# A third bank for transposed scores, one bank for maxima and outputs, and earlier weighted sums in attention steps

## What was changed

Transposed scores now take turns in three banks (0, 1 and 5) by a table, as the scores already did. Bank 5 had held the transposed maxima; they now go to bank 6, which they share with the transposes of the outputs and the output projection, and each user of it waits for the one before. The maxima are transposed at place 5, where it was place 3. The weighted sums stand at places 1, 3, 5 and 7, where it was 3, 5, 7 and 9. Each of their first three key tiles waits for its own masked probabilities, where the first had waited for all of them. ScalarE takes the sums at place 8, where it was after the last place. The transposes to channels move to place 8 of step 1, and the output projection, which had been at place 8 of step 1, to place 2 of step 2. In a pair of banks with two products each, the second product of the scores now comes ahead of that of the transposed scores, and so does its signal.

```diff
-        MAX_AT = 3
+
+        ST_USES = (2, 0, 1, 2, 1, 0, 1, 2, 0, 1)
+        ST_SINCE = [next(d for d in range(1, BANKS) if ST_USES[(k - d) % BANKS] == ST_USES[k]) for k in range(BANKS)]
+        ST_FREE = max(ST_SINCE)
+
+        SUMS_AT, MAX_AT, TOKENS_AT, CHANNELS_AT, OUTPUT_AT = (1, 3, 5, 7), 5, (1, 1, 7, 1), 8, 2
...
-            st, sm, pv, t0, t1 = bank[0:2], (bank[2], bank[3], bank[7]), bank[4], bank[5], bank[6]
+            st, sm, pv, t1 = (bank[0], bank[1], bank[5]), (bank[2], bank[3], bank[7]), bank[4], bank[6]
...
-                pe.wait_ge(st_taken, SEQ_BANKS * (2 * half + par) + BANKS * t + k + 1)
+                n = SEQ_BANKS * (2 * half + par) + BANKS * t + k
+                pe.wait_ge(st_taken, n + 1 + ST_FREE - ST_SINCE[k])
...
-                st_more, s_more = next(here_products, None), next(ahead_products, None)
+                s_more = next(ahead_products, None)
+                st_more = next(here_products, None)
+                (s_more or s_last).then_inc(s_psum, 1)
                 (st_more or st_last).then_inc(st_psum, 1)
-                (s_more or s_last).then_inc(s_psum, 1)
-
-            def max_transpose(half, par, t):
-                step = STEPS * (2 * half + par) + t
+
+            def max_transpose(half, par, t, out_of=None):
+
+                step = step_of(half, par, t)
                 pe.wait_ge(max_split, step + 3)
                 pe.wait_ge(max_sb, step)
+                if out_of is not None and exists(*out_of):
+                    oh, op, ot = out_of
+                    pe.wait_ge(out_taken, 6 * (2 * oh + op) + ot + (1 if ot == 0 else 2))
                 settled(pe)
-                nc.tensor.transpose(t0[0:MAX_N, 0:P // 2].bitcast(BF16),
+                nc.tensor.transpose(t1[0:MAX_N, 0:P // 2].bitcast(BF16),
                                     max_parts[:, t % 2].rearrange("p a n -> p (a n)"), ident_bf[:]).then_inc(max_psum, 1)

             def weighted(half, par, t, j):

+                w = 2 * half + par
+                pe.wait_ge(causal, 8 * (STEPS * w + t) + (5, 6, 8, 8)[j])
                 if j == 0:
-                    w = 2 * half + par
-                    pe.wait_ge(causal, 8 * (STEPS * w + t) + 8)
...
-                behind, out_of = moved(half, par, t, -1), moved(half, par, t, -2)
+                behind, out_of, done = (moved(half, par, t, -n) for n in (1, 2, 3))
                 for k in range(BANKS):
                     ahead = scores_ahead(half, par, t, k)
                     if exists(*here) and exists(*ahead):
@@ -553,17 +567,23 @@
                         st_bank(*here, k)
                     elif exists(*ahead):
                         s_bank(*ahead)
-                    if k == (3 if t == 2 else 1) and exists(*out_of):
+                    if t == 2 and k == OUTPUT_AT and exists(*done):
+                        pe.wait_ge(max_sb, step_of(*here) + 1)
+                        output(*done[:2])
+                    if k == MAX_AT and exists(*newest):
+                        max_transpose(*newest, out_of)
+                    if k == TOKENS_AT[t] and exists(*out_of):
+                        if t != 2:
+                            if exists(*here):
+                                pe.wait_ge(max_sb, step_of(*here) + 1)
+                        elif exists(*newest):
+                            pe.wait_ge(max_sb, step_of(*newest) + 1)
                         to_tokens(*out_of)
-                    if k == MAX_AT and exists(*newest):
-                        max_transpose(*newest)
-                    if k in (3, 5, 7, 9) and exists(*behind):
-                        weighted(*behind, k // 2 - 1)
-                    if t == 1 and exists(*out_of):
-                        if k == 5:
-                            to_channels(*out_of[:2])
-                        elif k == 8:
-                            output(*out_of[:2])
+                    if t == 1 and k == CHANNELS_AT and exists(*out_of):
+                        pe.wait_ge(max_sb, step_of(*newest) + 1)
+                        to_channels(*out_of[:2])
+                    if k in SUMS_AT and exists(*behind):
+                        weighted(*behind, SUMS_AT.index(k))
...
+                    pe.wait_ge(qk_taken, 2 * B + 1)
                     for m in range(MAX_STEP):
                         max_transpose(0, 0, m)
-            pe.wait_ge(qk_taken, 2 * B + 1)
...
-            st, pv, t0, t1 = bank[0:2], bank[4], bank[5], bank[6]
+            st, pv, t1 = (bank[0], bank[1], bank[5]), bank[4], bank[6]
...
-                nc.scalar.activation(prob[t % 2][:, k * T:(k + 1) * T], st[k % 2][:, :], ACT.Exp,
+                nc.scalar.activation(prob[t % 2][:, k * T:(k + 1) * T], st[ST_USES[k]][:, :], ACT.Exp,
...
-                nc.scalar.copy(max_t[:], t0[0:MAX_N, 0:P // 2].bitcast(BF16)).then_inc(max_sb, 1)
+                nc.scalar.copy(max_t[:], t1[0:MAX_N, 0:P // 2].bitcast(BF16)).then_inc(max_sb, 1)
...
-                    if k == MAX_AT + 1 and exists(*newest):
+                    if k == MAX_AT - 1 and exists(*newest):
                         take_max(*newest)
-                    if k == 7 and t == 1 and exists(*out_of):
+                    if k == CHANNELS_AT and t == 1 and exists(*out_of):
                         take_channels(*out_of[:2])
-                    if k == 7 and beside:
+                    if k == SUMS_AT[-1] + 1 and exists(*behind):
+                        take_weighted(*behind)
+                    if k == BANKS - 1 and beside:
                         beside()
-                if exists(*behind):
-                    take_weighted(*behind)
-
-            act.sem_inc(st_taken, 2)
+
+            act.sem_inc(st_taken, ST_FREE)
...
-                    if k == 0 and t == 2 and exists(*done):
-                        add_output(*done[:2])
                     ahead = scores_ahead(half, par, t, k)
                     if exists(*ahead):
                         maxima(*ahead)
-                    if k == 1 and exists(*out_of):
+                    if k == OUTPUT_AT and t == 2 and exists(*done):
+                        add_output(*done[:2])
+                    if k == TOKENS_AT[t] and exists(*out_of):
                         normalised(*out_of)
...
```

More of the change, by code:

```diff
@@ L204, in exists, with step_of @@
             return not isinstance(half, int) or 0 <= 2 * half + par < B
+        def step_of(half, par, t):
+            return STEPS * (2 * half + par) + t
         def row_tile(t):
@@ L461, in st_products @@
                     h, rows = HG * (t % 2) + 2 * pair + hh, slice(row_tile(t), row_tile(t) + TILE)
-                    yield nc.tensor.matmul(st[k % 2][:, col:col + width], kst[par][rows, h, j * P:(j + 1) * P],
+                    yield nc.tensor.matmul(st[ST_USES[k]][:, col:col + width], kst[par][rows, h, j * P:(j + 1) * P],
                                            qst[par][rows, h, j * P:T], start=True, stop=True)
@@ L604, in _ @@
             slot(B // 2, 0, 0)
-            pe.wait_ge(st_taken, SEQ_BANKS * B + 2)
+            pe.wait_ge(st_taken, SEQ_BANKS * B + ST_FREE)
             pe.wait_ge(max_sb, STEPS * B)
@@ L1165, in select @@
                     banks = prob[t % 2][:, 5 * pair * T:(5 * pair + 5) * T]
-                    first = SEQ_BANKS * (2 * half + par) + BANKS * t + 5 * pair + 2
+                    first = SEQ_BANKS * (2 * half + par) + BANKS * t + 5 * pair + ST_FREE
                     pool.wait_ge(st_taken, first + 2)
```

## The computation

```python
x = x + 0.5 * ffn(layernorm(x))       # x: (8, 512, 128) f32
x = x + attention(layernorm(x))
x = x + 0.5 * ffn(layernorm(x))

def attention(x):                     # 16 heads of 8 channels
    q, k, v = split(x @ Wqkv.T)
    q, k = rotary(q), rotary(k)
    scores = where(causal, q @ k.T / sqrt(8), -inf)   # (8, 16, 512, 512)
    return (softmax(scores) @ v) @ Wo.T

def ffn(x):                           # 8 experts, top 2 by x @ W_gate + b_gate
    h = relu(einsum('nd,edh->neh', x, W1) + b1)
    y = einsum('neh,ehd->ned', h, W2) + b2
    return einsum('ned,ne->nd', y, top2_weights)
```

## Baseline

| what | value |
|---|---|
| median of the kernel before | 595.47 us |
| profiled execution: its time, its span | 598.71 us, 597.0 us |
| PE busy, share of the span | 542.6 us, 91% |
| PE weight loads busy | 331.1 us, 55% |
| DVE busy | 504.1 us, 84% |
| ACT busy | 366.2 us, 61% |
| POOL busy | 241.4 us, 40% |
| exponentials (line 743), count and mean | 320, 601 ns |
| maxima (line 992), count and mean | 512, 524 ns |
| weighted sums (line 519), count and mean | 1024, 452 ns |

### Its profile

How to read it: one execution, slowest core, us unless ns; L and a number is a source line. 1 busy time by engine, 2 the same in 40 slices (tenths; PEclk the granted TensorE clock), 3 DMA queues, 4 the chain that set the end, 5 groups by cost and what they waited for, 6 DMA issues and landing times.

```text
span 597.0 us, 14897 instructions
## 1 busy us (share of the span) xinstructions
PE 542.6 (91%) x4144; PEld 331.1 (55%) x4144; DVE 504.1 (84%) x2219; ACT 366.2 (61%) x708; POOL 241.4 (40%) x495
## 2 busy tenths in 40 slices
PE   1999999999976989999999989899988899999996
PEld 1888888888842223323333333333323289898896
DVE  4799999998888899898989999898982278888876
ACT  3555557656422677676776777677656665565662
POOL 2116644775446445444444544444342311111100
PEclk9999999999977699999999999999987899999999
DMA  8600111141360111211121112111000000000001
GB/s 237 134 2 17 39 53 53 35 125 53 84 129 27 48 42 53 56 48 37 57 55 39 43 54 55 29 54 29 2 3 2 2 1 19 19 18 18 18 19 36
DMA packets 24963, 27.46 MB, mean 46 GB/s; under 512 B 6224, under 2 KB 20560, under 8 KB 24784
## 3 DMA queue, kind: packets, MB, share of 16 engines
q1 hardware_dynamic: 22544, 25.78, 16.4%
q10 hardware_dynamic: 2368, 1.12, 0.7%
HBM read 18.10 MB, written 8.39 MB: 44 GB/s over the span
## 4 chain that ended last, share of the span: by engine, by line
PE 51%; DVE 24%; issue 10%; ACT 6%; POOL 3%; DVEq 0%; POOLq 0%; ACTq 0%
PE bank L364 14%; DVE bank L992 13%; PE bank L519 7%; PE bank L462 5%; PE bank L346 5%; DVE row_max L992 4%; PE bank L348 4%; PE bank L347 4%; ACT prob L743 3%; PE bank L454 3%; PE bank L325 2%; DVE acc L911 2%; PE bank L529 2%; PE bank L539 1%; DVE x L911 1%
## 5 line engine op out<-in xcount | busy, mean ns | idle before, releaser
L992 DVE CUSTOM_DVE_ANT_0 bank<-bank,mask 128x512 f32<-128x512 f32 (+3 forms) x512 | 234.9, 524 | 20.4 <-PE bank L454 19.4
L743 ACT ACTIVATE prob<-bank 128x512 f32<-128x512 f32 x320 | 182.3, 601 | 84.6 <-PE bank L462 77.3
L1144 POOL TENSOR_SCALAR_AFFINE_SELECT prob<-prob 128x256 f32<-128x256 f32 x256 | 99.7, 407 | 142.1 <-ACT prob L743 141.9
L454 PE MATMUL bank<-kst,qst 61*128 61x512 bf16 (+3 forms) x512 | 123.8, 315 | 16.3 <-DVE row_max L992 11.2
L462 PE MATMUL bank<-qst,kst 64*128 64x512 bf16 (+3 forms) x512 | 124.5, 312 | 8.8 <-ACT prob L743 7.8
L911 DVE SCALAR_TENSOR_TENSOR acc<-bank,weight,acc 128x128 f32<-128x128 f32 x384 | 111.4, 344 | 16.3 <-PE bank L364 13.5
L364 PEld LDWEIGHTS bank<-w,hidden 128*128 128x128 f32 x768 | 100.3, 192 | 9.9 <-issue 2.2
L662 ACT ACTIVATE hidden<-bank,b 128x512 f32<-128x512 f32 x96 | 66.3, 690 | 62.0 <-PE bank L348 61.9
L364 PE MATMUL bank<-w,hidden 128*128 128x128 f32 x768 | 102.8, 277 | 0.4 <-DVE acc L911 0.4
L462 PEld LDWEIGHTS bank<-qst,kst 64*128 64x128 bf16 x512 | 40.9, 94 | 108.7 <-ACT prob L743 73.6
L519 PE MATMUL bank<-prob,v_win 128*9 128x512 f32 (+3 forms) x1024 | 96.6, 452 | 1.2 <-issue 0.2
(11 more groups left out here) (101 smaller groups left out, 697.9 us busy)
## 6 DMA issues: line engine op xcount, KB each, us to landing
qk_parts_dram<-qk_parts SPq DMA_DIRECT2D x48, 128.0 KB, 2.3
qst<-qk_parts_dram SPq DMA_DIRECT2D x64, 64.0 KB
kst<-qk_parts_dram SPq DMA_DIRECT2D x32, 96.0 KB
kst<-qk_parts_dram SPq DMA_DIRECT2D x32, 64.0 KB
qst<-qk_parts_dram SPq DMA_DIRECT2D x64, 32.0 KB
out<-x SPq DMA_DIRECT2D x8, 256.0 KB, 2.3
kst<-qk_parts_dram SPq DMA_DIRECT2D x32, 32.0 KB
x<-in_x SPq DMA_DIRECT2D x2, 256.0 KB, 4.7
```

Of the source, the lines that this page charges most:

```text
L454: yield nc.tensor.matmul(sm[S_USES[k]][:, col:col + width], qst[par][rows, h, i * P:(i + 1) * P], kst[par][rows, h, 0:width], start=True, ...
L743: nc.scalar.activation(prob[t % 2][:, k * T:(k + 1) * T], st[k % 2][:, :], ACT.Exp, scale=SCALE).then_inc(st_taken, 1)
L992: last = nc.vector.tensor_tensor_reduce(out=scores, in0=scores, in1=mask[:, T - width:T], scale=1.0, scalar=NEG, op0=ALU.add, op1=ALU.max, ...
L1144: nc.gpsimd.affine_select(out=out, in_=out, compare_op=ALU.is_ge, fill=0.0, base=0, pattern=pattern, channel_multiplier=-1).then_inc(causa ...
```

## Forecast, written ahead of the run

The vector engine, 92 to 94% busy in steady attention, was taken as the floor. Two thirds of at most 15 us of starvation, 10 us, plus about 1 us at the end: 595.5 - 11 = 584.5 us, range 577 to 595 us.

## Measured

The kernel now needs 3.0% less time.

The changed kernel takes 577.88 us (median of 4, 576.02 to 578.25), against 597.22 us for the kernel before in the same comparison. The ratio is 0.9701, with a 95% interval of 0.9658 to 0.9744. The profiled execution has a span of 576.2 us, 20.8 us shorter than before. Most executions of the kernel before fall into two groups, near 593.5 us with a mean granted clock of 0.974 and near 598.7 us with 0.966, and the profiled one (598.71 us) is of the second, so every difference between the two profiles is taken from the longer of them. In the comparisons of the experiments the medians of the kernel before are 593.96, 594.88 and 594.67 us, so the gain by medians is 16 to 19 us.

A forecast was written before the change was run, and what follows sets the result against it.

The forecast's parts named there:

- VectorE as the floor: Steady attention: VectorE is busy 92 to 94%, its work stays the same, and that work is the new floor.
- The steady part of the sum: Steady attention, about 250 us: VectorE's waits for scores make 15 us at most; two thirds, 10 us, come back.
- The end: End of attention, where two transposed banks are all the feed there is: about 1 us more gained.
- Lockstep of TensorE and ScalarE: Steady attention: with two transposed banks they hold each other, waits of 58.1 and 58.0 us in 220; third bank ends it.
- The earlier sums: Attention steps: weighted sums can start on the key tiles that are masked; no size of its own.
- Parting the two output products: End of a sequence: the 1.16 us projection follows directly on ScalarE's copy, VectorE idle 1.03 us behind it; parting them helps.
- The way to the other side: Maxima's load 1 us late in each of 32 steps, half covered: costs 16 us, 603 us; slower by over 1%: 0.10.

## Looking back

### Why the prediction was right, and what it got wrong

**The main cause is the third bank for transposed scores, together with places at which sharing another bank does no harm.** The changed kernel takes 577.9 us, against 597.2 us before. With the third bank taken away and nothing else, it takes 606.3 us, and 605.8 us when the maxima also get their own bank back. VectorE, the fullest engine, then waits 21.3 us for scores in 220 us, where with the third bank it waits 6.0 us. So with the new placement the third bank is worth 28 us, more than the whole gain, because the new placement with two banks is slower than the old one. The forecast was 584.5 us, with a range of 577 to 595 us, faster because VectorE would no longer starve for scores, and it held. The size was too small: 11 us were forecast, and 16 to 19 measured, by which median of the kernel before is taken (593.96 to 597.22 us).

**VectorE as the floor: right.** Before, it was idle for 6 to 8% of the steady part. Afterwards it is busy 39.1 and 39.3 of 40 us in two stretches of it, and its wait for scores fell from 13.1 to 6.0 us in the same 220 us.

**The steady part of the sum: right in size.** The forecast took two thirds of 15 us of starvation, 10 us. The 29 steps between the first and the 30th transpose of maxima became 11.6 us shorter (250.2 to 238.6 us), and VectorE's idle time in them fell from 18.0 to 8.1 us. The waits named as starvation, from which the 15 us were scaled up, gave back only about half of themselves, 13.1 to 6.0 us. The other idle time that went was in no term of the sum, so that the two thirds came out right partly by luck.

**The end: the term that was mis-sized.** The forecast had 1 us for the end of attention; between the two profiled executions it was 9.0 us (162.3 to 153.4 us from the 30th transpose to the end). The forecast took the end as a matter of two banks alone, and did not read the stretch from 440 to 460 us, where the mean granted clock is 0.76. There TensorE stood 0.96 us for VectorE's maxima and then 1.24 us at the transpose of maxima at place 3, behind a root of GpSimd for the next layer norm. It was busy only 0.69 of 2 us, and then ran at a granted clock of 0.50, so that eight products took 1.90 us that take 1.05 us otherwise. The clock fell at 443.7 us, as the stop of 1.24 us began, so that stop did not lower it by its length. With that transpose at place 5, and ScalarE's copy of it two places later too, the kernel before has an end of 157.5 us, 4.8 us shorter, and the low clock at 444 us is gone.

The other 4 us appear only when the third bank is there too: all kernels with two banks and the transpose at place 5 have ends of 157.5 to 158.2 us, the two with three banks 153.4 and 153.7 us. What in the third bank gives them is not shown. The low clock is a candidate, since the granted clock of the whole end is 0.96 in the kernel before, 0.98 with the transpose at place 5, and 0.99 in the changed kernel. ScalarE's share of the next layer norm, which the change moves from place 7 to the last place in steps of the last sequence, is no cause by itself, as the two-bank kernels with the new places have it too.

Nor does every execution of the kernel before have such an end. They took 592.7 to 599.0 us, and the profiled one took 598.7. By an estimate from the mean clocks, 0.966 near 598.7 us and 0.974 near 593.5 us, the shorter ones had 9 to 10 us less at the low clock, which at half speed is worth about 5 us. If that time lay at the end, then about 4 of the 9.0 us remain as the gain over the shorter ones; no trace of a shorter one shows where it lay.

**Lockstep of TensorE and ScalarE, read from 58 us of waits: right in direction, wrong as a measure.** The forecast said that with two banks the two hold each other, and that the third bank ends it. The weight loads wait 58.9 us for the exponentials after the change, as long as before. ScalarE's wait for the transposed scores fell only from 58.1 to 50.4 us. VectorE's wait for scores, 13.1 to 6.0 us, shows the gain.

**The earlier sums: named as a part of the gain, and none of it.** With the sums back at their old places, and one wait for all masked probabilities, the changed kernel takes 576.9 us.

**Parting the two output products: not shown to matter.** The forecast pointed to the 1.03 us of idle VectorE behind the projection. The kernel before with the products parted and all else as it was takes 596.1 us, within the noise of no change, and its 29 steps are 1.8 us shorter (250.2 to 248.4 us). Whether parting matters once three banks are there was not tried on its own.

**The way to the other side is real, and was met in other kernels.** The forecast named a load of the maxima that comes too late, and the bank that they share with outputs. The late load appears in the kernel before with the transpose at place 5: the weight loads wait 8.9 us for it in 220 us, the products 6.1 us, and the whole takes 599.7 us. But that kernel also has ScalarE's copy of the maxima two places later, which the change leaves where it was, and in the changed kernel the waits show no late load. The shared bank costs nothing at the new places (605.8 us without sharing, 606.3 us with, both with two banks). But with the third bank put in and the places of the maxima, sums and outputs nearly as before, TensorE waits for VectorE to empty the shared bank 24 times, 16.8 us in 220 us, and the kernel takes 610.4 us. So neither half of the change is good by itself: new places with two banks 606 us, the third bank with old places 610 us, both 578 us. Which of the new places is the one that frees the shared bank was read from that wait, between tokens at place 1 and maxima at place 3; it was not tried by moving that one alone. In the same kernel ScalarE takes the maxima behind place 2, two places earlier than before, and stands 12.9 us for them, so the 610.4 us may not be the price of the shared bank alone. The new order of the two products in a pair of banks is in every kernel that was built from the changed one, and was not tried alone.

The wait for the shared bank keeps the transpose from overwriting outputs that VectorE has not read. The Trainium skill (PSUM — Partial Sum Buffer, "PSUM bank collisions raise a hardware error") asks for more: semaphores are to guard PSUM by bank, not by address, since two engines may not be in one bank and quadrant at once. No run here shows such a collision.

### What to carry to other kernels

When PSUM is full, one more bank for a stream that two engines hand over costs a bank somewhere else, and the two belong to one change: judge them together, with the users of the shared bank set so far apart that the slower engine has emptied it in its normal turn. Look for the gain in the idle time of the fullest engine, not in the longest wait of the others. And read the ends of a stage on their own, with the granted clock beside the busy time: two waits of TensorE, of 0.96 and 1.24 us, stood there around the start of a stretch at 1.2 GHz, and with one transpose placed two places later the end was 4.8 us shorter. Compare several executions before a difference of a few us between two profiles is given a cause: those of one kernel lay 5 us apart here.

### What the hardware showed that was not expected

The granted clock also falls in the middle of steady attention, with no long stop ahead of it. In the profiled execution of the kernel after this happened once, and VectorE's longest wait for scores, 1.5 us, stands at its end:

```profile
284.00:287.00 3.00, 2.43 (x28) 0.72 (x29) 3.00 (x15) 2.32 (x6) 1.16 (x3) 1.00 0.17 48
287.00:288.00 1.00, 0.89 (x8) 0.49 (x8) 1.00 (x5) 1.00 (x3) 0.50 (x2) 1.00 0.23 78
288.00:291.50 3.50, 3.50 (x22) 1.20 (x21) 2.23 (x10) 1.29 (x3) 1.88 (x7) 0.56 0.22 55
```

```profile
291.80 0.43 DVE L1012 CUSTOM_DVE_ANT_0 bank<-bank,mask 128x256 f32<-128x256 f32 x1 [1.54 <-PE bank L462]
```

TensorE had been busy 2.43 of the 3 us up to 287 us, with the other engines at work, and from 288 to 291.5 us its mean clock is 0.56. That step takes 9.5 us where its like takes 7.7 us. With the sums back at their old places the clock is 1.00 in every stretch from 280 to 460 us, in which the 1.0 us between the two medians (576.9 and 577.9 us) may have its reason. One of the four executions of the kernel after had a mean clock of 0.975 in place of 0.969, and it took 576.02 us where the others took 577.80 to 578.25 us, which fits; it was not tested.

A faster step time can also hide in its neighbour: with the output products parted, the step that had them became 0.6 us shorter and the next one 0.3 us longer, for the same total.
